# Cross-attention and a routed feed-forward layer: expert number loaded earlier, queries turned in another bank, bias added by POOL, a reordered beginning

### What does this kernel compute?

```python
def attention(x, ctx, w_proj, b_proj):      # 16 heads of 16
    q = x.reshape(B, T, H, d) * scale
    k = ctx.reshape(B, S, H, d) * scale
    w = softmax(einsum('bthd,bshd->bhts', q, k))
    out = einsum('bhts,bshd->bthd', w, ctx.reshape(B, S, H, d)).reshape(B, T, W)
    return out @ w_proj.T + b_proj
def ffn(x, Wr, br, W1, b1, W2, b2):         # 8 experts, the best one for each token
    expert_idx = argmax(x @ Wr.T + br)
    h = relu(einsum('td,efd->etf', x, W1) + b1)      # 1024 hidden features
    y = einsum('etf,edf->etd', h, W2) + b2
    return y[expert_idx, arange]
x = x + attention(layernorm(x), ctx, w_proj, b_proj)
x = x + ffn(layernorm(x), Wr, br, W1, b1, W2, b2)
```

### What does the change do?

TensorE reads the number of a tile's expert at the head of the step. In steps before 15 the queries are turned in the bank `second` and not in `mixed`. VectorE's residual add comes behind the operations of the argmax (`top_f`, `hot`, `chosen`); before, it stood behind the aggregate of the first norm. The bias of the projection is no longer split in three bf16 parts and added by a matmul: POOL adds it to the residual's rows of x. The first loads are issued in another order, all from SyncE; the masks and the other constants are loaded apart; TensorE starts with 56 matmuls of ones on ones; ScalarE's first activation is one on a tile of one column.

```diff
         @block.sync
+            load_x(0)
+            sp.dma_start(cst[:, 0:FIRST_CONSTS], consts[:, 0:FIRST_CONSTS]).then_inc(cst_in, 16)
+            load_x(1)
+            load_k(0)
+            load_x(2)
+            load_k(1)
+            load_x(3)
+            sp.dma_start(b_proj_sb[:, :], spread(b_proj, 0, P)).then_inc(consts_in, 16)
+X
         @block.gpsimd
+                if s.has(1):
+                    b = s.item(1)
+                    if b == 0:
+                        pool.wait_ge(consts_in, CONSTS_IN)
+                    pool.wait_ge(xr_in[b % 2], 16 * (b // 2 + 1))
+                    pool.tensor_tensor(xr_sb[b % 2][:, :], xr_sb[b % 2][:, :], b_proj_sb[:, :], ALU.add).then_inc(xr_ready, 1)
...
         @block.scalar
-            act.dma_start(b_proj_sb[:, :], spread(b_proj, 0, P)).then_inc(consts_in, 16)
...
+            act.wait_ge(warm_set, 1)
+            act.activation(warm[:, :], warm[:, :], ACT.Exp)
...
-                    act.activation(q_t[b % 4][:, :, :], bank_m[:, :].rearrange("p (g t) -> p g t", t=P), ACT.Copy).then_inc(q_read, 1)
+                    src = bank_y if s.number < LEAD - 1 else bank_m
+                    act.activation(q_t[b % 4][:, :, :], src[:, :].rearrange("p (g t) -> p g t", t=P), ACT.Copy).then_inc(q_read, 1)
...
         @block.tensor
+            pe.wait_ge(warm_set, 2)
+            for _ in range(WARM_UP):
+                pe.matmul(bank_y[:, 0:P], ones_bf[:, :], ones_bf[:, :], start=True, stop=True)
             pe.wait_ge(cst_in, 16)
-            pe.wait_ge(consts_in, CONSTS_IN)
             pe.wait_ge(consts_set, CONSTS_SET)
...
             def step(s):
+                if s.has_tile(1):
+                    e = pe.value_load(tile_expert[0:1, s.tile(1):s.tile(1) + 1], min_val=0, max_val=E - 1)
                 if s.has(1):
...
-                    e = pe.value_load(tile_expert[0:1, i:i + 1], min_val=0, max_val=E - 1)
                     second_layer(i, 0, e)
...
-                    else:
-                        pe.wait_ge(q_read, s.item(-2) + 1)
-                    pe.matmul(bank_m[:, 0:D], ones_bf[:, :], b_proj_parts[:, :], start=True, stop=False)
                     for c in range(KC):
-                        last = pe.matmul(bank_m[:, 0:D], o_t[:, c, :], w_proj_sb[:, c, :], start=False, stop=(c == KC - 1))
+                        last = pe.matmul(bank_m[:, 0:D], o_t[:, c, :], w_proj_sb[:, c, :], start=(c == 0), stop=(c == KC - 1))
...
                 if s.has(-3):
                     pe.wait_ge(norm1, b + 1)
-                    if s.has(2):
+                    if s.number < LEAD - 1:
+                        bank = bank_y
+                        if s.has(4):
+                            pe.wait_ge(n_read, s.item(4) + 1)
+                        elif s.has(-2):
+                            pe.wait_ge(q_read, s.item(-2) + 1)
+                    else:
+                        bank = bank_m
                         pe.wait_ge(x2_done, s.item(2) + 1)
...
                     if s.number < LEAD - 1:
                         bank = bank_y
+                        pe.wait_ge(q_read, s.item(-3) + 1)
...
         @block.vector
-                dve.tensor_copy(b_proj_parts[:, :], b_proj_sb[:, :]).then_inc(split, 1)
...
-                dve.tensor_copy(b_proj_parts[:, :], kept).then_inc(consts_set, 1)
-            def step(s):
-                if s.number == -5:
+                if s.number == 1:
                     prepare()
...
+                if n2:
+                    dve.wait_ge(proj_done, b2_ + 1)
+                    dve.wait_ge(xr_ready, b2_ + 1)
+                    dve.tensor_tensor(r2[:, 0:D], bank_m[:, 0:D], xr_sb[b2_ % 2][:, :], ALU.add).then_inc(x2_done, 1)
```

More of the change, by code:

```diff
@@ L50 @@
 CONST_WIDTH = 0
-for _name, _n in (("ident", P), ("before", P), ("taken_first", E), ("given_first", E), ("expert", E),
-                  ("lane", 1), ("power", 1), ("round", 1), ("part0", 1), ("part1", 1), ("part2", 1)):
+for _name, _n in (("ident", P), ("taken_first", E), ("given_first", E), ("expert", E),
+                  ("lane", 1), ("power", 1), ("round", 1), ("before", P)):
     CONST_COLS[_name] = (CONST_WIDTH, CONST_WIDTH + _n)
@@ L149, in build @@
         b_proj_sb = sb("b_proj_sb", [P, D], F32)
-        b_proj_parts = sb("b_proj_parts", [P, D], BF16)
         w_proj_sb = sb("w_proj_sb", [P, KC, D], F32)
@@ L203, in build @@
         tile_expert = sb("tile_expert", [P, TILES], I32)
+        warm = sb("warm", [P, 1], F32)
         w1_now = [sb(f"w1_now{i}", [P, KC, F], F32) for i in range(3)]
@@ L214, in build @@
         t_out = [sb(f"t_out{i}", [P, D], F32) for i in range(2)]
-        cst_in, consts_in, consts_set = sem("cst_in"), sem("consts_in"), sem("consts_set")
+        cst_in, mask_in, consts_in = sem("cst_in"), sem("mask_in"), sem("consts_in")
+        consts_set, masks_set, pad_set, warm_set = sem("consts_set"), sem("masks_set"), sem("pad_set"), sem("warm_set")
         b2_in, w2_in, spare_written = sem("b2_in"), sem("w2_in"), sem("spare_written")
@@ L225, in build @@
         pv_done, pv_read, back_done = sem("pv_done"), sem("pv_read"), sem("back_done")
+        xr_ready = sem("xr_ready")
         recip_done, o_done, o_turned, o_read = sem("recip_done"), sem("o_done"), sem("o_turned"), sem("o_read")
@@ L243, in build @@
         CONSTS_IN = 16 * 5
-        CONSTS_SET = 9
+        CONSTS_SET = 4
+        MASKS_SET = 2
+        FIRST_CONSTS = CONST_WIDTH - P
+        WARM_UP = 56
         NUMBERS = 9
@@ L261, in _, with load_x, load_k @@
         def _(sp):
+            def load_x(b):
+                sp.dma_start(x_sb[b % 4][:, :], x_rows[b * P:b * P + P, :]).then_inc(x_in[b % 4], 16)
+            def load_k(b):
+                sp.dma_start(k_t[b % 4][:, :, :].rearrange("p g s -> p (g s)"),
+                             ctx_heads[b * P:b * P + P, :]).then_inc(k_in[b % 4], 16)
+            load_x(0)
[6 more added lines that the diff above has]
+            sp.dma_start(b_proj_sb[:, :], spread(b_proj, 0, P)).then_inc(consts_in, 16)
+            load_k(2)
+            sp.dma_start(w_proj_sb[:, :, :], w_proj_t.rearrange("(c p) n -> p c n", p=P)).then_inc(consts_in, 16)
+            sp.dma_start(cst[:, FIRST_CONSTS:CONST_WIDTH], consts[:, FIRST_CONSTS:CONST_WIDTH]).then_inc(mask_in, 16)
+            sp.dma_start(wr_sb[:, :, :], wr_t.rearrange("(c p) n -> p c n", p=P)).then_inc(consts_in, 16)
+            sp.dma_start(b_r_sb[:, :], spread(b_r, 0, P)).then_inc(consts_in, 16)
+            sp.dma_start(b1_sb[:, :, :], b1_cols).then_inc(consts_in, 16)
+            load_k(3)
             def step(s):
@@ L275, in step @@
                     sp.dma_start(t_in[i % 4][:, :], routed[bass.ds(first, P), :]).then_inc(t_loaded[i % 4], 16)
-                if s.has(-7):
+                if s.has(-7, 4):
                     b = s.item(-7)
[L278 to L283, removed]
+                    sp.wait_ge(norm1, b - 3)
+                    load_x(b)
+                if s.has(-3, 4):
                     b = s.item(-3)
[L285 to L288, removed]
+                    sp.wait_ge(shifted_done, b - 3)
+                    load_k(b)
                 if s.has(0):
@@ L302, in step @@
                 if s.number == 2:
-                    sp.wait_ge(consts_set, CONSTS_SET)
+                    sp.wait_ge(pad_set, 1)
                     sp.dma_start(routed[SPARE:SPARE + P, :], pad[:, :]).then_inc(spare_written, 16)
@@ L325, in _ @@
             pool.wait_ge(number_set, 5)
-            pool.memset(pad[:, D:D + 1], NOWHERE).then_inc(consts_set, 1)
+            pool.memset(pad[:, D:D + 1], NOWHERE).then_inc(pad_set, 1)
             for p in range(4):
@@ L538, in step @@
                     b = s.item(2)
+                    if b == 0:
+                        pe.wait_ge(consts_in, CONSTS_IN)
+                        pe.wait_ge(masks_set, MASKS_SET)
                     pe.wait_ge(o_read, b + 1)
@@ L567, in step @@
                     pe.wait_ge(norm1, b + 1)
-                    if s.has(2):
+                    if s.number < LEAD - 1:
[6 more added lines that the diff above has]
+                        bank = bank_m
                         pe.wait_ge(x2_done, s.item(2) + 1)
-                    elif s.has(-2):
-                        pe.wait_ge(q_read, s.item(-2) + 1)
                     parts = q_pad[b % 2][:, :, :, :].rearrange("p g j d -> p g (j d)")
-                    turn(bank_m, 0, [parts[:, g, :] for g in range(PER)]).then_inc(q_turned, 1)
+                    turn(bank, 0, [parts[:, g, :] for g in range(PER)]).then_inc(q_turned, 1)
                 if s.has_tile(1):
@@ L636, in _ @@
         def _(dve):
-            def prepare():
[L639 to L643, removed]
+            dve.memset(warm[:, :], 0.0).then_inc(warm_set, 1)
+            dve.memset(ones_bf[:, :], 1.0).then_inc(warm_set, 1)
@@ L644, in prepare @@
+            for p in range(2):
+                dve.memset(q_pad[p][:, :, :, DH:ROWS], 0.0).then_inc(consts_set, 1)
```

(40 more changed lines are left out.)

### What did one profiled run look like?

One profiled execution on the slowest core, in us unless ns is written; L12 is line 12 of the kernel. 1 busy time (PEld: TensorE's weight loads), 2 busy tenths in 40 slices (PEclk: granted clock), 3 DMA queues, 4 the chain that ended last, 5 costly groups with the idle time before them and its releaser, 6 DMA issues. The chain is left out here.

```text
span 556.9 us, 16280 instructions
## 1 busy us (share of the span) xinstructions
PE 505.0 (91%) x5791; PEld 443.4 (80%) x5791; DVE 289.9 (52%) x1392; ACT 249.9 (45%) x576; POOL 130.1 (23%) x245
## 2 busy tenths in 40 slices
PE   0668999998899999999999999898999999999993
PEld 0557777776788888888888888788999999999992
DVE  5557888787755555555554555343444443444210
ACT  2256666666545544554444444433423333333330
POOL 3102333333222222222222222222221111111011
PEclk9999999999999999999999999999999999999997
DMA  3465566659724444444444433333656655455500
GB/s 108 143 182 172 177 193 193 212 182 303 247 97 145 156 154 154 155 154 155 144 144 147 145 126 127 125 116 107 208 185 214 206 187 187 179 172 181 178 1 0
DMA packets 38015, 88.54 MB, mean 159 GB/s; under 512 B 5678, under 2 KB 24625, under 8 KB 32817
## 3 DMA queue, kind: packets, MB, share of 16 engines
q1 hardware_dynamic: 32976, 77.85, 43.4%
q0 software_dynamic: 3408, 8.66, 4.2%
q10 hardware_dynamic: 1552, 1.00, 0.6%
HBM read 77.58 MB, written 10.82 MB: 159 GB/s over the span
## 5 line engine op out<-in xcount | busy, mean ns | idle before, releaser
L476 PE MATMUL second<-w_sb,hid 128*128 x624 | 149.3, 382 | 11.2 <-issue 9.5
L476 PEld LDWEIGHTS second<-w_sb,hid 128*128 128x128 f32 x624 | 112.5, 190 | 24.8 <-issue 12.7
L389 ACT ACTIVATE hid<-hidden,b_now 128x128 f32<-128x128 f32 x220 | 62.7, 368 | 108.7 <-PE hidden L466 105.1
L466 PE MATMUL hidden<-t_nt,w_now 128*128 128x128 f32 x880 | 107.2, 275 | 0.0
L466 PEld LDWEIGHTS hidden<-t_nt,w_now 128*128 128x128 f32 x880 | 104.3, 192 | 1.1
L408 ACT ACTIVATE p_t<-scores 128x2048 f32<-128x2048 f32 x32 | 60.1, 1880 | 55.4 <-PE scores L458 55.4
L350 POOL DMA_INDIRECT out<-t_out,t_id x39 | 39.5, 1013 | 180.2 <-DVE t_id L819 180.2
L823 DVE TENSOR_REDUCE smax<-scores 128x16 f32<-128x2048 f32 x32 | 73.1, 2286 | 8.8 <-PE scores L458 8.2
L364 POOL DMA_INDIRECT routed<-row,spot_i x32 | 32.9, 1028 | 101.4 <-DVE spot_i L711 101.4
L730 DVE TENSOR_TENSOR row<-mixed,xr_sb 128x256 f32<-128x256 f32 x32 | 13.6, 424 | 81.4 <-PE mixed L546 81.4
L389 ACT ACTIVATE hid<-scores,b_now 128x128 f32<-128x128 f32 x92 | 26.2, 367 | 48.5 <-PE scores L466 47.4
(11 more groups left out here) (109 smaller groups left out, 658.2 us busy)
## 6 DMA issues: line engine op xcount, KB each, us to landing
w_now<-in_w_rows SPq DMA_DIRECT2D x39, 1024.0 KB, 5.4
k_t<-in_ctx_heads SPq DMA_DIRECT2D x32, 256.0 KB, 3.1
w_sb<-in_w_chunks SPq DMA_DIRECT2D x16, 512.0 KB, 4.8
t_in<-routed SPq DMA_DIRECT2D x39, 136.0 KB, 2.2
v_one<-in_ctx_rows SPq DMA_DIRECT2D x32, 136.0 KB, 3.1
x_sb<-in_x SPq DMA_DIRECT2D x32, 128.0 KB, 2.1
xr_sb<-in_x SPq DMA_DIRECT2D x32, 128.0 KB, 3.4
b_sb<-in_b SPq DMA_DIRECT2D x1, 1024.0 KB, 8.5
```

The costliest lines, as they stand in the source:

```text
L389: act.activation(hid[i % 2][:, n, :], src[:, c, :], ACT.Relu, bias=b1_now[i % 2][:, n:n + 1]).then_inc(hid_read, 1)
L466: last = pe.matmul(bank[:, c, :], w1_now[i % 3][:, k, f:f + P], t_nt[i % 2][:, k, :], start=(k == 0), stop=(k == KC - 1))
L476: last = pe.matmul(bank_y[:, 0:D], hid[i % 2][:, n, :], w2, start=(n == 0), stop=(n == FC - 1))
```

### How fast was the old version?

| | |
|---|---|
| median of 3 runs | 560.57 us (559.4 to 561.68) |
| profiled execution, time and span | 558.71 us, 556.9 us |
| TensorE matmul busy | 505.0 us (91%) |
| VectorE busy | 289.9 us (52%) |
| ScalarE busy | 249.9 us (45%) |
| POOL busy | 130.1 us (23%) |
| granted TensorE clock, mean | 0.994 |
| TensorE share of the chain that ended last | 34% |

### What was expected?

TensorE was taken as the bound from about 150 us on, the chain through four score banks from 29 to 130 us. Savings of 8.5 + 2.5 + 3 + 6 = 20 us turn 560.6 into 540.6; predicted 541 us, range 535 to 550.

### Faster or slower?

The kernel now needs 4.0% less time.

The changed kernel takes 537.13 us (median of 4 runs, 536.28 to 542.01), against 561.12 us (559.4 to 561.82) for the kernel before. The ratio is 0.9595, 95% interval 0.9533 to 0.9656: faster by 24 us. The other 2.4 us are spread: in seven later runs on each of two occasions the kernel before had medians of 559.09 and 558.84 us.

The account below looks back on a forecast made before the run.

Parts of the forecast that it names:

- the beginning: Start of the kernel: constants first, no bias splitting and TensorE kept at work start scores near 10.5 us; 6 us in all.
- the early steps: Early stretch: turning the queries in a free bank, before the residual, saves about 0.25 us in each of 13 steps, 3 us.
- the bias matmul: Middle stretch: its removal saves 2.5 us over about 17 steps, from 0.11 to 0.22 us of the chain of waits.
- POOL's add: Early stretch: the add on POOL is off the path; the sum gives it no cost.
- the load of the expert number: Middle stretch: at the head of the step the load is covered; 8.5 us off 8.9 us of issue in 15 steps.
- TensorE had no gap after 365 us: Late stretch, after 365 us: TensorE has no gap, so nothing of the change acts there but the end.
- strongest way to end slower: POOL's adds hold its queue and disturb VectorE, load latency only moves: about 581 us; chance of slower 0.02.
- The disturbance of VectorE's maximum: Score chain, in the slower case: POOL's adds disturb VectorE's reductions, an assumed 1 us in each of 32 steps.

### Why was the prediction right, and where its terms were off?

The change was forecast to bring 20 us, to 541 us with a range of 535 to 550; it brought 24 us, to 537.13 us, of which the traces account for 21.6 us. That the gain sits in the mixed steps, the beginning and the early steps was right. The sum came close because its errors cancelled: the load and the beginning brought more than forecast, the bias matmul less, and POOL's add cost something.

**Main cause: the load of the expert number, forecast at 8.5 us.** TensorE's sequencer read the tile's expert from memory right before the first half of the second layer, behind the router's matmuls of 8 columns, and TensorE stood idle 0.55 to 0.77 us for it in each mixed step. Put back alone, it made the changed kernel take 549.27 us instead of 537.13: 12.1 us. The mixed step went from 13.80 to 14.50 us, and 17 steps at 0.70 us are 11.9 us. In the profiled executions a spell of half clock (1.9 us) and a longer beginning (0.9 us) came on top, and a shorter passage to the mixed steps (2.3 us) went off, so about 12 us stay. The mechanism was right, the size was too small: the term was read off the idle column, 0.56 us in 15 steps. The forecast also said that TensorE had no gap after 365 us; it had two from this load, 0.60 us at 370.04 us, and 0.70 us hidden in the 1.67 us wait at 381.55 us that the trace puts down to ScalarE. At the head of the step the load follows sixteen matmuls of a first layer and shows no gap, as forecast. The Trainium skill, "TensorE: Matmul & The Clock Gate", section "Architectural detail: the array is 16× 32×32, not 1× 128×128", gives TensorE a queue of 64 instructions; no run here shows that number. What the runs show is that the same load cost 0.70 us behind matmuls of 8 columns and nothing behind sixteen of 128 columns.

**The bias matmul, forecast at 2.5 us: wrong.** Its record lasts 0.28 us and the chain of waits gave it 0.11 to 0.22 us a step. With a matmul of zeros of the same size in its place the mixed step was 13.83 us instead of 13.80, and the kernel 536.76 us. It costs 0.02 to 0.03 us a step, under 1 us in all. The step that failed is taking a share of the chain in which records overlap for the time that goes when the instruction goes.

**Early steps, forecast at 3 us:** they brought 2.55 us. Turning the queries in another bank takes the residual out from ahead of them; with the queries back in the old bank the step was 7.08 us, against 6.91 after and 7.13 before. The bound of this stage stayed the chain of scores, maximum, shifted scores and exponential.

**Beginning, forecast at 6 us:** it brought 6.93 us. The forecast took some 4.3 us from an earlier start of the scores, at 10.5 us, and the rest from shorter matmuls, unless idle gaps brought the slow ones back. The start came 6.75 us earlier, at 8.03 us, and the matmuls gave the other 0.2 us: the gaps did bring them back. With the waits for all constants put back, and the earlier x and the missing split of the bias kept, the first scores started at 14.77 us, as before (14.78), and the kernel took 544.94 us. Without the warm-up matmuls it took 535.49 us, no longer than with them: the matmuls of ones made the first scores short, TensorE was idle 2.4 us behind those scores, and the three sets that followed took 2.09 us again, where later sets take 1.17 us.

**POOL's add, forecast as off the path: wrong around step 15.** POOL waited 5.85 us for the residual's rows with the scattered write behind it; the write came late, the residual waited for its buffer, and TensorE stood 2.4 us. With the add behind the write that wait was gone and the kernel took 535.66 us. Between the early and the mixed steps, for which the forecast had no term, the kernel lost 1.39 us. The forecast's strongest way to end slower had this mechanism, but laid 1 us on each of 32 steps; it struck once. Three profiled executions with the changed order on POOL had it, where POOL's wait for the rows was 5.50 to 5.97 us, and three did not, at 4.44 to 4.73 us. The disturbance of VectorE's maximum did not come: its median was 2290 ns before and after. But small VectorE operations were held up where they met the add: `given_x` took 0.72 us and not 0.15 us, and the step that followed lasted 10.30 us, against 9.76 us with the add behind the write, where it held up nothing in that step.

What stays open: the residual's later place on VectorE and the early table load on ScalarE were not tried by themselves. The other terms leave them 0.05 us in an early step, of which the bias matmul has 0.02 us. In the mixed steps the load and the bias matmul account for 12.5 of the 13.69 us; no run shows where the rest comes from.

### What carries over to other kernels?

A register load on TensorE's queue costs its latency only where too little work is queued ahead of it: put it behind long matmuls, and take its price from the length of a step with it and without it, not from the idle column. Before you move work to an engine with spare time, look at what stands behind it in that engine's queue and whose buffer that frees; a wait for a transfer belongs behind such a write. Look also at which operations of other engines the moved work will run beside: here the better place in the queue cost 1.0 us of the 2.4 us that it saved. At the start, hold each engine back only for what its first instruction reads, and check after a warm-up whether the matmuls that follow the next idle gap are short.

### What did the runs show of the hardware that was not expected?

- A warm-up did not last. The 56 matmuls kept TensorE busy from 1.09 to 6.24 us, the scores at 8.03 us took 1.17 us, and after 2.4 us of idle time behind them the granted clock was 0.50 (1.2 GHz) from 12 us on, up to about 25 us, with scores at 2.09 us. The Trainium skill, "TensorE: Matmul & The Clock Gate", section "What's actually happening", has these two levels, the lower for an idle engine, and this trace agrees.
- The recorded clock can say 1.00 while matmuls are slow. Without the warm-up, and in the kernel before, the sets took 2.09 us at a granted clock of 1.00 in the rows. The Trainium skill, "TensorE: Matmul & The Clock Gate", section "Seeing it yourself", warns that such events can be unreliable, which fits these rows. Durations of one kind of matmul were the safer sign here.
- A tiny VectorE operation can take as long as a POOL operation. `given_x` on one partition and eight elements takes 0.15 us; where it met POOL's add of 128x256 (0.73 us, from 128.35 us) it took 0.72 us and both ended within 0.02 us. Before the change, without POOL's add, its longest was 165 ns. With the add behind the write it met the add of 112.71 us and took 0.74 us; one step later `given`, of the same size, took 0.58 us beside the add. The Trainium skill, "SBUF — State Buffer", section "SBUF: two separate sides", says that an operation of VectorE with two inputs from SBUF and one of GpSimd that reads SBUF shut each other out for a whole instruction, which fits these rows. It is not free: the steps with these meetings lasted 10.30, 7.70 and 8.11 us, against 9.76, 7.11 and 7.67 us where the same steps had none. The two rows in the timeline after:

```profile
128.35 0.73 POOL L389 TENSOR_TENSOR xr_sb<-xr_sb,b_proj_sb 128x256 f32<-128x256 f32 x1 [4.29 <-DMA xr_sb<-in_x]
128.38 0.72 DVE L773 CUSTOM_DVE_ANT_0 given_x<-chosen,given 1x8 f32<-1x8 f32 x1
```
